# Two coded units multiplied inside attention's last batch

### What is the reference?

```python
x = x + attention(layernorm(x))            # 32 heads of 16, rotary, causal softmax, 512x512 projections
n = layernorm(x)
x = x + (silu(n @ Wg.T) * (n @ Wu.T)) @ Wd.T   # coded: W[o, i] = q[o, i] * s[o, i // 128], width 1792
x = x + series_and_ffn(layernorm(x))       # gated power series of 6 terms, and a silu layer of width 1248
x = x + lora_experts(layernorm(x))         # top 2 of 8 experts of rank 16
```

### What does the change do?

The first two coded units (n = 0 and 1, groups 0 to 3 by m = 2n + g) are multiplied at four steps of attention's last batch and its end, and taken out of their banks there; before, only the first group stood there, behind the last projection. Before it is multiplied, TensorE waits for the last exponentials of banks 0 to 2 and the copy out of bank 3. In the last batch the seeds of the last unit of scores are no longer written. Statistics, norms, turns and splits of the next phase are put at other steps.

```diff
@@ mask (ScalarE)
                     u, j = n // 3, n % 3
+                    if isinstance(b, int) and (b, u) == (B - 1, UNITS - 1):
+                        return
                     act.wait_ge(pr_full[j], b * 8 + (u + 1))
@@ attention
+        def scores_free(pe):
+            for j in range(3):
+                pe.wait_ge(pr_full[j], 8 * B)
+            pe.wait_ge(tp_free[0], 12 * B + 1)
@@ class TokenPhase
     TENSOR_BESIDE = {
-        "out.1": "turn.0", "score.18": "turn.1", "pv.6": "turn.2", "end.at.0": "turn.3",
-        "end.o.0.1": "turn.4", "end.o.1.0": "turn.5", "end.o.1.1": "gate.0",
+        "flip.13": "turn.0", "score.21": "turn.1", "pv.6": "turn.2", "flip.23": "gate.0",
+        "end.at.0": "turn.3 gate.1", "end.o.0.1": "turn.4", "end.at.1": "gate.2",
+        "end.o.1.1": "turn.5 gate.3",
     }
     VECTOR_BESIDE = {
-        "stack.0.0.0": "stats.0", "score.7": "stats.1", "flip.5": "stats.2", "score.14": "stats.3",
-        "flip.14": "low.0", "flip.16": "stats.4", "score.21": "low.1", "out.5": "stats.5",
-        "flip.23": "low.2", "end.at.0": "low.3", "end.at.1": "low.4 scale.0 low.5",
+        "stack.0.0.0": "stats.0", "score.8": "stats.1", "o.1.1": "stats.2", "flip.10": "stats.3",
+        "out.2": "stats.4", "score.20": "low.0", "flip.22": "low.1", "flip.23": "stats.5 low.2",
+        "out.7": "leave.0", "end.at.0": "scale.0 low.3 leave.1", "end.at.1": "low.4 leave.2",
+        "end.o.1.1": "low.5 leave.3",
     }
     SCALAR_BESIDE = {
-        "pv.0": "norm.0", "mask.9": "norm.1", "mask.13": "high.0", "score.18": "high.1",
-        "score.22": "norm.2", "score.23": "high.2", "pv.7": "norm.3",
-        "end.at.0": "codes.0 high.3 norm.4 norm.5", "end.at.1": "high.4 codes.1 codes.2 high.5",
+        "pv.0": "norm.0", "flip.9": "norm.1", "score.18": "high.0", "score.22": "high.1",
+        "flip.21": "norm.2", "score.23": "codes.0 high.2 norm.3", "pv.7": "leave.0 codes.1",
+        "end.at.0": "norm.4 high.3 leave.1 norm.5 codes.2", "end.at.1": "high.4 leave.2 high.5 leave.3",
     }
@@ scalar (vector likewise)
+                elif kind == "leave":
...
+                    leave(k // 2, k % 2)
         for n in range(N0):
-            leave(n, 0)
+            if n >= 2:
+                leave(n, 0)
...
-            leave(n, 1)
+            if n >= 2:
+                leave(n, 1)
@@ tensor
                 elif kind == "gate":
-                    coded(0, 0)
+                    if k == 0:
+                        attention.scores_free(pe)
+                    coded(k // 2, k % 2)
...
-                if m > 0:
+                if m > 3:
                     coded(n, g)
```

More of the change, by code:

```diff
@@ L699, in attention_phase @@
         att.sync, att.gpsimd, att.scalar, att.vector, att.tensor = sync, gpsimd, scalar, vector, tensor
-        att.tail_free, att.banks_free = tail_free, banks_free
+        def scores_free(pe):
+            for j in range(3):
+                pe.wait_ge(pr_full[j], 8 * B)
+            pe.wait_ge(tp_free[0], 12 * B + 1)
+        att.tail_free, att.banks_free, att.scores_free = tail_free, banks_free, scores_free
         return att
@@ L1072, in beside @@
                     codes(k)
-            if step == "end.at.1":
-                act.wait_ge(self.s_cst, 48)
-                nc.scalar.activation(self.cdis[:, :], self.disc[:, :], ACT.Exp, scale=-1.0).then_inc(self.s_cd, 1)
+                elif kind == "leave":
+                    if k == 0:
+                        act.wait_ge(self.s_cst, 48)
+                        nc.scalar.activation(self.cdis[:, :], self.disc[:, :], ACT.Exp, scale=-1.0
+                                             ).then_inc(self.s_cd, 1)
+                    leave(k // 2, k % 2)
         attention.scalar(act, beside)
         for n in range(N0):
-            leave(n, 0)
+            if n >= 2:
+                leave(n, 0)
             if n in NORM_AT:
@@ L1308, in beside @@
                     down_scale(k)
-            if step == "end.o.1.1":
-                dve.wait_ge(self.s_cst, 48)
-                leave(0, 0)
+                elif kind == "leave":
+                    if k == 0:
+                        dve.wait_ge(self.s_cst, 48)
+                    leave(k // 2, k % 2)
         attention.vector(dve, beside)
```

### Where does the old version spend its time?

How to read it: one execution, slowest core, us unless ns; L and a number is a source line. 1 busy time by engine, 2 the same in 40 slices (tenths; PEclk the granted TensorE clock), 3 DMA queues, 4 the chain that set the end, 5 groups by cost and what they waited for, 6 DMA issues and landing times.

```text
span 1366.2 us, 22337 instructions
## 1 busy us (share of the span) xinstructions
PE 1308.7 (96%) x7987; PEld 1092.2 (80%) x7987; DVE 900.0 (66%) x1645; ACT 806.6 (59%) x1647; POOL 392.1 (29%) x324
## 2 busy tenths in 40 slices
PE   6899999999999888999999999999999999999996
PEld 5688888888888666788788787778888888888885
DVE  5889899898898868666766877776432232333345
ACT  4889898898988987656656666632211221213332
POOL 3121111211112117566766776510210120210000
PEclk9999999999999999999999999999999999999999
DMA  4110000000000113001201400200100010000001
GB/s 160 47 48 1 1 0 0 0 0 0 0 0 0 49 47 108 1 1 47 77 1 47 124 8 1 62 5 20 46 24 0 24 47 0 24 0 1 31 32 61
DMA packets 15495, 39.23 MB, mean 29 GB/s; under 512 B 2240, under 2 KB 2624, under 8 KB 14912
## 3 DMA queue, kind: packets, MB, share of 16 engines
q1 hardware_dynamic: 15424, 38.30, 8.5%
HBM read 34.10 MB, written 4.19 MB: 28 GB/s over the span
## 4 chain that ended last, share of the span: by engine, by line
PE 82%; DVE 9%; ACT 3%; issue 3%; POOL 2%; DMA 0%; DVEq 0%; POOLq 0%; ACTq 0%
PE PB L63 17%; PE PB L65 17%; PE PB L64 17%; PE PB L1550 6%; PE PB L1552 6%; PE PB L639 6%; PE PB L597 3%; PE PB L656 2%; PE PB L625 2%; PE PB L1421 1%; DVE tT L1194 1%; DVE X L1211 1%; PE PB L619 1%; PE PB L1510 1%; PE PB L667 1%
## 5 line engine op out<-in xcount | busy, mean ns | idle before, releaser
L1194 DVE SCALAR_TENSOR_TENSOR tT<-PB,tsgu,tT 128x512 f32<-128x512 f32 x224 | 157.7, 745 | 100.1 <-PE PB L1552 93.6
L925 POOL TENSOR_TENSOR tT<-tT 128x512 f32<-128x512 f32 x112 | 171.0, 1526 | 135.2 <-DVE tT L1194 135.2
L1014 ACT ACTIVATE tT<-PB,tsgu 128x512 f32<-128x512 f32 x224 | 141.8, 685 | 114.1 <-PE PB L1552 107.9
L397 ACT ACTIVATE taPR<-PB,anmx 128x128 f32<-128x128 f32 (+1 forms) x512 | 179.5, 440 | 30.5 <-DVE anmx L500 29.6
L1550 PE MATMUL PB<-tXTH,tQ 128*128 128x512 f32 x448 | 177.3, 396 | 9.9 <-DVE tT L1194 7.6
L1552 PE MATMUL PB<-tXTL,tQ 128*128 128x512 f32 x448 | 174.7, 390 | 0.0
L1385 DVE TENSOR_TENSOR tHF<-PB,tSG 128x512 f32<-128x512 f32 x40 | 27.7, 691 | 180.9 <-PE PB L65 180.9
L500 DVE TENSOR_REDUCE anmx<-PB 128x2 f32<-128x512 f32 (+1 forms) x192 | 129.9, 681 | 9.2 <-PE PB L625 5.7
L320 POOL TENSOR_TENSOR taRA<-taRA,taRB 128x512 f32<-128x512 f32 x31 | 39.8, 1283 | 326.7 <-DVE taRB L475 326.7
L63 PE MATMUL PB<-tXTH,tGUH 128*128 128x512 f32 x320 | 125.2, 391 | 0.0
L65 PE MATMUL PB<-tXTH,tGUL 128*128 128x512 f32 x320 | 124.6, 389 | 0.0
(11 more groups left out here) (182 smaller groups left out, 3221.2 us busy)
## 6 DMA issues: line engine op xcount, KB each, us to landing
tRGI<-in_gu SPq DMA_DIRECT2D x14, 512.0 KB, 4.3
tRG<-in_gu SPq DMA_DIRECT2D x10, 512.0 KB, 3.5
X<-in_x SPq DMA_DIRECT2D x8, 512.0 KB, 3.5
X<-in_wqkvo SPq DMA_DIRECT2D x4, 1024.0 KB, 6.4
out<-X SPq DMA_DIRECT2D x8, 512.0 KB, 2.8
tRDI<-in_d SPq DMA_DIRECT2D x14, 256.0 KB, 2.7
tSC<-in_sd SPq DMA_DIRECT2D x14, 256.0 KB, 3.9
tRD<-in_d SPq DMA_DIRECT2D x10, 256.0 KB, 3.2
```

The source lines that it names most:

```text
L397: ins = nc.scalar.activation(PR[:, j, h * w:(h + 1) * w], SC[j][:, h * w:(h + 1) * w], ACT.Exp, bias=nmx[:, j, h:h + 1])
L925: nc.gpsimd.tensor_tensor(t[:, 0, :], t[:, 0, :], t[:, 1, :], ALU.add).then_inc(self.s_sum, 1)
L1014: nc.scalar.activation(self.T[:, m % 4, p, :], PB[k][:, :], ACT.Identity, scale=self.sgu[:, c:c + 1]).then_inc(self.s_ta, 1)
L1194: nc.vector.scalar_tensor_tensor(t, PB[k][:, :], self.sgu[:, c:c + 1], t, ALU.mult, ALU.add).then_inc(self.s_tv, 1)
```

### How fast was the old version?

| | before |
|---|---|
| time, median of 3 | 1367.34 us |
| the profiled execution's own time | 1367.98 us |
| span of the profile | 1366.2 us |
| TensorE busy | 1308.7 us (96%), 7987 matmuls |
| VectorE busy | 900.0 us (66%) |
| ScalarE busy | 806.6 us (59%) |
| GpSimd busy | 392.1 us (29%) |
| mean granted TensorE clock | 0.994 of full speed |
| share of the chain of waits, TensorE / VectorE / ScalarE | 82% / 9% / 3% |

### What was predicted before the run?

TensorE was taken to bound the full coded stage, VectorE its startup. Unit 2's eviction 3.2 us earlier, with the seed copy 3.7 us, gave 1367.3 - 3.7 = 1363.6 us, range 1360.6 to 1367.0 us.

### What happened to the run time?

About level: a run takes 0.23% less time than it did.

| | before | changed |
|---|---|---|
| time, median | 1367.70 us (19 runs, 1366.20 to 1369.96) | 1364.65 us (19 runs, 1362.94 to 1366.77) |
| ratio of times | 1 | 0.9977, 95% interval 0.9970 to 0.9984 |
| the profiled execution's own time, span | 1367.98, 1366.2 us | 1364.32, 1362.5 us |
| TensorE busy, matmuls | 1308.7 us, 7987 | 1306.2 us, 7987 |
| VectorE, ScalarE, GpSimd busy | 900.0, 806.6, 392.1 us | 900.0, 805.6, 391.4 us |

The kernel is 3.05 us faster by the medians, 0.23% by the ratio (2.2 to 4.1 us by its interval). The work is the same; only three operations of ScalarE are gone.

A forecast was written before the change was run, and what follows sets the result against it.

The forecast's parts named there:

- six waits of TensorE: At the seam: TensorE's waits of almost 5 us take in 24 moved coded matmuls, 5.5 us.
- The sum: Unit 2's eviction on ScalarE comes 3.2 us earlier, near 513.2 us; with the seed copy 3.7 us in all.
- The step to 509.6 us: Behind the projections: unit 1's last matmul ends near 509.6 us instead of 514, 4.4 us earlier.
- the projections would start 1 to 3 us later: Attention's end: the first group, a statistics pair and a norm pair precede its last output, delaying projections 1 to 3 us.
- the seed copies: Three ScalarE copies fall away; only one, about 0.5 us, stands on the path before the last exponentials.
- the table load: Ahead of unit 2's eviction: the first silu's 1.28 us load stays behind the last evictions of units 0 and 1.
- From the seam to the end: Startup to 550 us shifts as a whole, and the full stage hands the 3.7 us on to the end.

The follow-up runs named there:

- the reordered kernel: Kernel with the silu table loaded early, with VectorE's weight operations of down tiles 0 and 1 put behind unit 2's eviction; 1367.13 us, ratio 0.9998.

### Why was the prediction right, and where it missed?

**The main cause.** The coded matmuls of the first two units, moved ahead into attention's last steps, are the gain. There TensorE waited while a result went from engine to engine, and 24 of the 32 matmuls of units 0 and 1 that stood behind the last projection now stand among those steps. Shown: with every other part of the change kept and only these matmuls and their evictions (the copies of the products out of their banks) put back, the kernel took 1369.89 us, against 1364.65 us with them moved and 1367.7 us before. In the traces, counted from a common point ahead of the change, its end is 3.28 us behind the changed kernel's and within 0.21 us of the kernel before. With unit 0 moved and unit 1 put back, the kernel took 1366.70 us.

**What the gaps gave.** The forecast summed six waits of TensorE to almost 5 us (they are 4.81 us) and held that the matmuls move into them. Only two were filled: 1.40 us for the low half of the attention output is gone, and 0.83 us for the last weighted values has become 0.47 us ahead of the first moved matmul. Two small ones stay (0.49 and 0.63 us, 0.48 and 0.62 us before), and the last two, 0.63 and 0.85 us, lay behind the last projection and gave way to a new one of 2.36 us. From the last exponentials to ScalarE's eviction of unit 2, TensorE's idle time went from 4.35 to 3.31 us and its busy time from 23.70 to 21.47 us, with 125 and 124 matmul records. The forecast had no term for the second. The granted clock of that stretch was 0.94 before and 1.00 in the changed kernel, whose low clock comes only behind that eviction. So most of the shortening is time in which TensorE counts as busy, and how it divides between the clock and the closer packing of the matmuls was not separated.

**The sum.** From the common point, ScalarE's eviction of unit 2 moves from 72.14 to 68.92 us, 3.22 us, where the forecast had 3.2 us. It added 0.5 us for a seed copy, 3.7 us in all; the measured gain is 3.05 us (2.2 to 4.1 us), and 3.49 us by the two traces. That the eviction came out so close is partly luck, as the clock was in no term. Two parts are known at an equal clock up to that eviction: moving unit 1 gives 2.05 us, and the new places of the small work together with moving unit 0 give 0.04 us, that is nothing. By themselves the new places of statistics, norms and turns delay the attention output by 0.99 us before any clock difference; by the eviction the delay is 1.84 us, a part of which is the lower clock.

**The step to 509.6 us.** The forecast put unit 1's last matmul 4.4 us earlier, with its end near 509.6 us; its start is at 509.15 us, and 4.62 us earlier by the common point. So 1.40 us of it are lost up to the eviction, where the forecast lost 1.2 us. It also said that the projections would start 1 to 3 us later for the work put ahead of them: they start 2.63 us later, and end only 1.03 us later. From first to last projection matmul it was 10.11 us before and is 8.51 us now. With only the seeds dropped, at the full clock, it was 9.39 us: 0.72 us of this goes with the clock. With unit 0 moved and unit 1 put back it was 8.36 us, with the wait of 1.40 us still in it: most of the rest is a pair of turns of the next phase, 0.80 us of TensorE, that stood between the projections and is now behind them. In the kernel before:

```profile
503.58 1.04 PE L1421 MATMUL PB<-ident,tXN 128*128 128x128 f32 x8
504.38 0.48 PE L63 MATMUL PB<-taWH,taATH 128*128 128x512 f32 x1
```

Unit 1's first eight matmuls, in the wait of 1.40 us, cost the projections 0.15 us (8.51 against 8.36 us), where eight matmuls take 1.8 us elsewhere.

**Where it missed: the seed copies.** One copy of 0.5 us was said to stand on the path ahead of the last exponentials. With the copies dropped alone, these exponentials came 0.15 us earlier; 0.27 us showed at the first turn of the attention output, and 1.13 us at unit 2, most of it behind the place where the clock fell before and did not fall in that kernel. In time it was 0.8 us, with an interval that takes in zero. In the whole change the exponentials came no earlier at all (44.14 against 44.09 us).

**Where it holds only in part: the table load.** The forecast held that part of the shift stays behind because the silu's table load of 1.28 us stands ahead of unit 2's eviction, and that the startup follows this eviction as a whole. The first is right: loaded early, in an idle stretch of ScalarE, the table brought that eviction 1.35 us forward. The second is not: the stage behind came no earlier (0.22 us later in the trace, 1365.39 us by the median). VectorE's two weight operations ahead of its half of the eviction then ran into GpSimd's operations and took 1.77 us each instead of 0.68 us, and TensorE, which waited 1.48 us for that half, spent 6.82 us instead of 3.41 us at the lower clock. Taking one limit away uncovered others close behind it; which of the two took the gain was not separated. With those operations behind the eviction instead, ScalarE waited 3.24 us for one of them, and the kernel took 1367.13 us.

The slower weight operations agree with the Trainium skill, SBUF — State Buffer, section "SBUF: two separate sides": it calls the port pair that VectorE and GpSimd share an exclusive lock, held for the whole instruction by whichever starts first, where the VectorE operation has two inputs in SBUF and the GpSimd one reads SBUF. In the trace the two operations ended 0.55 and 0.56 us behind the end of the GpSimd operation that they met. The changed kernel's trace agrees in the other direction too: VectorE's evictions, with one large input in PSUM, took 1.41 us for two both beside a GpSimd operation (at 513.78 us) and without one (at 509.12 us).

The table load's own price agrees as well: the Trainium skill, ScalarE: Activation LUTs, section "What ACT_TABLE_LOAD costs", has about 1283 ns for it, and the trace 1.28 us. The page adds a drain of about 1380 ns for every switch of tables, and here the measurement differs: ScalarE's operation ahead of the load ended at 509.53 us, the load started at 509.55 us and the silu at 510.85 us, with no room for a drain.

**From the seam to the end.** The forecast had the shift handed on unchanged through the startup and the full stage: 3.22 us at ScalarE's eviction of unit 2, 3.35 us at VectorE's next statistics 16 us later, 3.49 us at the end. For this change that step held. The eviction alone does not carry the stage, as the early table load shows. VectorE, back to back from 518 to 531 us, sets the pace of the startup in the trace: with one pair of its statistics, 1.27 us, put into an idle stretch at the end of attention, the stage moved by 0.85 us and the end by 1.16 us in the trace, though the medians (1364.80 against 1364.65 us) don't show it.

### What carries over to other kernels?

At a seam between two stages, count the waits of the engine that bounds the next stage, and put that stage's first units into them, even where this delays the old stage's last steps: projections that started 2.6 us later still gave a kernel 3 us faster. Price every part of the rearrangement by itself: here the new places of the small work cost about 1 us or more, moving the first unit only made up for it, and what was won at an equal clock came with the second. Before a difference of traces is called the price of a part, look whether the granted clock fell at the same place in both: here up to 0.9 us of a mark's shift may be its work. An operation on the chain of waits is worth its length only if nothing else holds the same step, as a table load of 1.28 us was worth nothing here: before taking it away, look at what the other engines do in the time that it would free.

### What was not expected of the hardware?

- VectorE operations on two SBUF operands took 0.68 us, or up to 1.77 us when one began during a GpSimd operation, and less when it began late in it (0.98 us at 496.92 us in the changed kernel, where the GpSimd operation ended at 497.35 us). Work that comes earlier by 1.3 us can thus cost 2.2 us more.
- TensorE fell to the lower of its two clock levels (1.2 instead of 2.4 GHz) with only short waits around: at 513.83 us, behind a wait of 2.36 us, in the changed kernel, and within a wait of 1.48 us in the kernel with the early table load. Its matmuls then started 0.43 us apart instead of 0.23 us, for 3.5 us and for 5.7 us. In the reordered kernel, behind a wait of 3.82 us, the first six matmuls still came 0.23 to 0.31 us apart and the lower level showed only after them. In the kernel before it fell at 493.65 us, with waits of 0.83, 0.48 and 0.62 us ahead; without the seeds, with the same waits to 0.01 us (0.83, 0.48 and 0.63 us), it did not fall there. So these waits alone do not tell whether it falls.
- One program's runs differ with their mean granted clock: the changed kernel took 1366.5 us at 0.991 (three runs) and 1364.4 us at 0.994 (nine runs). A difference of 1 us between kernels is thus better read from a common point in the traces than from medians of ten runs, where the clock fell at the same place in both.
